# A decoder layer on one core: another block order, buffers cleared at the outset, and identity turns while inputs load

**Profile.** How to read it: one execution, slowest core, us unless ns; L and a number is a source line. 1 busy time by engine, 2 the same in 40 slices (tenths; PEclk the granted TensorE clock), 3 DMA queues, 4 the chain that set the end, 5 groups by cost and what they waited for, 6 DMA issues and landing times.

```text
span 304.9 us, 4830 instructions
## 1 busy us (share of the span) xinstructions
PE 255.8 (84%) x1474; PEld 132.7 (44%) x1474; DVE 252.8 (83%) x577; ACT 236.2 (77%) x367; POOL 68.0 (22%) x88
## 2 busy tenths in 40 slices
PE   3999868997899999879699799967979899993990
PEld 1443224333344455333334265525546736681470
DVE  2399999999999998998988788998899798743532
ACT  4499689859999998898948998999884467932732
POOL 5287210653513004530000020050000150003001
PEclk9999999999999999999969999999999999997697
DMA  6999000000000000000000000000001000010101
GB/s 192 291 225 196 25 1 2 10 12 12 6 13 4 9 12 0 0 2 8 11 5 12 2 4 0 2 10 11 14 2 37 0 1 3 2 34 0 35 2 34
DMA packets 18533, 9.48 MB, mean 31 GB/s; under 512 B 2757, under 2 KB 18508, under 8 KB 18508
## 3 DMA queue, kind: packets, MB, share of 16 engines
q1 hardware_dynamic: 18448, 9.16, 13.3%
q10 hardware_dynamic: 60, 0.02, 0.0%
HBM read 7.07 MB, written 1.05 MB: 27 GB/s over the span
## 4 chain that ended last, share of the span: by engine, by line
ACT 32%; PE 30%; DVE 18%; issue 15%; POOL 2%; DMA 2%; ACTq 0%; DVEq 0%; SPq 0%; POOLq 0%
PE bank L473 7%; PE bank L644 4%; PE bank L607 4%; ACT r L1061 4%; PE bank L492 3%; PE bank L556 3%; ACT probT L1024 3%; ACT prob L1017 3%; DVE h_buf L1516 2%; ACT q_buf L1005 2%; ACT hs L1086 2%; DVE h_buf L1491 2%; PE bank L530 2%; ACT iv_buf L995 2%; DVE q_buf L1500 2%
## 5 line engine op out<-in xcount | busy, mean ns | idle before, releaser
L473 PE MATMUL bank<-xT,waiv_sb 128*128 128x512 f32 x192 | 97.2, 622 | 11.0 <-DVE iv_buf L1482 4.2
L473 PEld LDWEIGHTS bank<-xT,waiv_sb 128*128 128x128 f32 x192 | 34.0, 194 | 51.9 <-issue 31.2
L336 POOL TENSOR_SCALAR a_buf<-a_buf 128x512 f32<-128x512 f32 x32 | 28.9, 903 | 102.0 <-ACT a_buf L986 100.6
L1491 DVE TENSOR_TENSOR_SCAN h_buf<-a_buf,restart 128x520 f32<-128x520 f32 x32 | 40.4, 1262 | 9.2 <-POOL a_buf L336 9.1
L1516 DVE TENSOR_TENSOR_SCAN h_buf<-a_buf,q_buf 128x520 f32<-128x520 f32 x32 | 40.3, 1261 | 0.1
L343 POOL TENSOR_TENSOR rstd<-ve,minus_half 128x4 f32<-128x4 f32 x12 | 15.6, 1300 | 106.3 <-DVE less L1571 106.0
L492 PE MATMUL bank<-h_buf,wmix_sb 128*128 128x512 f32 x64 | 32.7, 602 | 0.0
L1061 ACT ACTIVATE r<-r,drop,rstd 128x128 f32<-128x128 f32 x48 | 19.7, 481 | 15.5 <-POOL drop L346 15.5
L986 ACT ACTIVATE a_buf<-bank,vec 128x512 f32<-128x512 f32 x32 | 21.8, 687 | 9.3 <-PE bank L473 7.1
L607 PE MATMUL bank<-attnT,w_sb 128*128 128x512 f32 (+1 forms) x40 | 23.7, 694 | 2.4 <-ACT attnT L1048 2.0
L556 PEld LDWEIGHTS bank<-v,probT 128*64 128x64 f32 x512 | 18.0, 140 | 16.5 <-issue 11.4
(11 more groups left out here) (202 smaller groups left out, 420.6 us busy)
## 6 DMA issues: line engine op xcount, KB each, us to landing
ctx_key<-in_ctx_dram SPq DMA_DIRECT2D x2, 1024.0 KB, 13.7
kexp<-cT SPq DMA_DIRECT2D x128, 8.0 KB
waiv_sb<-in_L_attn_W_aiv_dram SPq DMA_DIRECT2D x4, 384.0 KB, 5.8
x_nat<-in_x_dram SPq DMA_DIRECT2D x4, 256.0 KB, 7.0
ctx_nat<-in_ctx_dram SPq DMA_DIRECT2D x4, 256.0 KB, 4.0
out_dram<-r SPq DMA_DIRECT2D x4, 256.0 KB, 2.3
wmix_sb<-in_L_attn_W_mix_dram SPq DMA_DIRECT2D x1, 512.0 KB, 6.9
w_sb<-in_L_ffn_rW_dram SPq DMA_DIRECT2D x2, 256.0 KB
```

What stands on the lines that cost most here:

```text
L336: nc.gpsimd.tensor_scalar(seqs(a_buf, ct), seqs(a_buf, ct), 1.0, TINY, ALU.min, ALU.max).then_inc(a_clamped, 1)
L473: nc.tensor.matmul(held(what, g * CT + ct)[:, :], waiv_sb[:, part, ct * P:(ct + 1) * P], xT[:, g * TOK:(g + 1) * TOK], start=True, stop=Tr ...
L1491: nc.vector.tensor_tensor_scan(h_buf[:, ct, :], a_buf[:, ct, :], restart[:, :], 0.0, ALU.mult, ALU.add).then_inc(g_made, 1)
```

**Starting point.**

- time, median of 3 (lowest to highest): 306.73 us (305.71 to 309.19)
- the profiled execution: its time / its span: 306.72 us / 304.9 us
- mean granted TensorE clock: 0.967
- busy TensorE / VectorE / ScalarE / GpSimd: 255.8 / 252.8 / 236.2 / 68.0 us
- chain that ended last: ScalarE 32%, TensorE 30%, VectorE 18%, issue 15%

**Computes.**

```python
aiv = x @ W_aiv                                   # 128 -> 3 * 1024
a_proj, i_proj, v = jnp.split(aiv, 3, axis=-1)
a, i = jax.nn.sigmoid(a_proj + decay_bias), jax.nn.sigmoid(i_proj)
signal = jnp.sqrt(jnp.maximum(1.0 - a * a, 1e-08)) * (i * v)
h = _chunked_scan(a, signal)                      # h[t] = a[t] * h[t-1] + signal[t], limited where decay is tiny
x = layernorm(x + h @ W_mix + b_mix)
score = einsum('bhqd,bhkd->bhqk', q, k) / sqrt(8) # q from x, k and v from ctx; masked
x = layernorm(x + ((softmax(score) @ v) @ Wp.T + bp) * mask)
logits = x @ routing_W.T + expert_bias            # 8 experts, the best 2 weighed by sqrt(softplus)
hdn = silu(x @ rW1[e] + rb1[e])                   # 64 wide, each expert, and one shared expert
x = layernorm(x + shared + sum_e(cf[e] * (hdn @ rW2[e] + rb2[e])))
```

**Patch.**

- The buffers `kexp` are cleared by VectorE and `v2` by GpSimd, both before the recurrence begins.
- TensorE turns the identity matrix four times (`warm_up`) after turning the first inputs, four times between `turn_x2(3)` and `logits(3)`, and four times at the very end, behind the last residual.
- The weights of the projections load in five parts (1, 1, 2, 2, 2 blocks) instead of four of 2 blocks.
- Every engine's list of calls has another order, with other banks and other waits for them. VectorE's small constants (`stage_b_constants`) move from behind `decay(0, 2)` to behind `state(0, 7)`, and ScalarE's list has 53 table loads where it had 61.
- Stages B and C are written over `CHUNKS`, each here a whole group of 4 tiles, so the shapes of their instructions stay.

```diff
@@ sync
-            for n in range(4):
-                cols = slice(n * REC // 4, (n + 1) * REC // 4)
-                sp.dma_start(waiv_sb[:, :, cols], w3[:, :, cols]).then_inc(waiv_in[n], 16)
+            for n, (first, last) in enumerate(WAIV_PARTS):      # ((0, 1), (1, 2), (2, 4), (4, 6), (6, 8))
+                part = slice(first * P, last * P)
+                sp.dma_start(waiv_sb[:, :, part], w3[:, :, part]).then_inc(waiv_in[n], 16)
@@ gpsimd
-            def spaces():
-                for n in range(2):
-                    nc.gpsimd.memset(kexp[n][:, :, :, :], 0.0).then_inc(kexp_cleared, 1)
-                for n in range(2):
-                    step(nc.gpsimd.memset(v2[n][:, :, :, :], 0.0))
...
+            for n in range(2):
+                step(nc.gpsimd.memset(v2[n][:, :, :, :], 0.0))
+                step(nc.gpsimd.memset(v2[n][0:S, :, :, DK:VC], 1.0))
+                last = nc.gpsimd.memset(v2[n][S:P, :, :, VC + DK:2 * VC], 1.0)
...
             clamp(0, 3)
-            spaces()
             clamp(0, 4)
...
-            values2(0, behind=(a_clamped, 12))
-            inverse_root(1, 0)
             clamp(1, 4)
             clamp(1, 5)
             clamp(1, 6)
+            values2(0, behind=(a_clamped, 15))
+            root_group(0)
@@ tensor
+            def warm_up(n, to, after=None):
+                if n == 0:
+                    pe.wait_ge(ident_made, 1)
+                emptied(after)
+                for t in range(TG):
+                    nc.tensor.transpose(tile(bank[to], t), ident[:, :], ident[:, :])
...
             prep(0)
+            warm_up(0, 6)
             project_i(0, 0)
             prep(1)
-            project_a(0, 0)
-            project_a(0, 1, after=(prep_copied, 1))
+            project_a(0, 0, after=(prep_copied, 1))
+            project_a(0, 1)
+            project_a(0, 2, after=(i_made, 1))
+            project_a(0, 3)
             project_v(0, 0)
...
+            turn_x2(3, after=(attn_made, 16))
+            warm_up(1, 3, after=(hw_made, 9))
+            logits(3, after=(res_made[3], 3))
...
             experts_out(3, 5)
+            warm_up(2, 5, after=(res_made[3], 4))
@@ vector
             nc.vector.memset(pads(restart[:, :]), GSTART).then_inc(dve_const, 1)
+            for n in range(2):
+                nc.vector.memset(kexp[n][:, :, :, :], 0.0).then_inc(kexp_cleared, 1)
             dve.wait_ge(dve_const, DVE_CONSTS)
...
-            stage_b_constants()
...
             state(0, 7)
-            gate_input(1, 1)
...
+            stage_b_constants()
```

More of the change, by code:

```diff
@@ L149, in decoder_layer @@
         key_in = sem("key_in")
-        waiv_in = [sem(f"waiv_in{n}") for n in range(4)]
+        WAIV_PARTS = ((0, 1), (1, 2), (2, 4), (4, 6), (6, 8))
+        waiv_in = [sem(f"waiv_in{n}") for n in range(len(WAIV_PARTS))]
         vec_in, small_in = sem("vec_in"), sem("small_in")
@@ L200, in decoder_layer @@
         BANKS = {
[L201 to L218, removed]
+            "prep": "2764526234503",
+            "za": "26505174535572730741131234701774",
+            "zi": "56726063264047761533510470250077",
+            "zv": "11302147632642314766462114177521",
+            "mix": "1223",
+            "turned": "1732",
+            "x1": "7355",
+            "scores": "32764305413041562064201060541214",
+            "probs": "40061300633430431152624705662727",
+            "values": "7476631564660507",
+            "attn": "3105",
+            "out": "7636",
+            "x2": "4537",
+            "logits": "2774",
+            "hidden": "57367472753163042360",
+            "cf": "3174",
+            "spread": "0504525436727147",
+            "y": "6145",
         }
@@ L468, in project @@
                     pe.wait_ge(prep_copied, 1)
-                    pe.wait_ge(waiv_in[ct // 2], 16)
+                    pe.wait_ge(waiv_in[[n for n, (first, last) in enumerate(WAIV_PARTS) if first <= ct < last][0]], 16)
                 elif ct == 0:
@@ L559, in values, with turn_attn, out_proj @@
                 last.then_inc(pv_ready, 1)
-            def turn_attn(g, after=None):
-                pe.wait_ge(attn_made, (g + 1) * TG)
+            def turn_attn(c, after=None):
+                pe.wait_ge(attn_made, tiles_to(c))
                 emptied(after)
-                for t in range(TG):
-                    last = nc.tensor.transpose(tile(held("attn", g), t), attn[:, t, :], ident[:, :])
+                for t in range(CHUNKS[c][1]):
+                    last = nc.tensor.transpose(tile(held("attn", c), t), attn[:, slots(c).start + t, :], ident[:, :])
                 last.then_inc(attn_turned, 1)
-            def out_proj(g, after=None):
-                if g == 0:
+            def out_proj(c, after=None):
+                wide = CHUNKS[c][1]
+                if c == 0:
                     pe.wait_ge(bp_step, 2 * PART - 1 + PART)
@@ L573, in out_proj @@
                 emptied(after)
-                nc.tensor.matmul(held("out", g)[:, :], three[:, :], bp_bf[:, None, :].to_broadcast([ROWS, TG, D]),
+                nc.tensor.matmul(held("out", c)[:, 0:wide * P], three[:, :], bp_bf[:, None, :].to_broadcast([ROWS, wide, D]),
                                  start=True, stop=False, skip_group_check=True)
-                pe.wait_ge(attnT_made, g + 1)
-                for t in range(TG):
-                    last = nc.tensor.matmul(tile(held("out", g), t), tile(attnT, t), wpT[:, :], start=False, stop=True,
+                pe.wait_ge(attnT_made, c + 1)
@@ L579, in out_proj, with turn_x2 @@
+                for t in range(wide):
+                    last = nc.tensor.matmul(tile(held("out", c), t), tile(attnT[:, cols(c)], t), wpT[:, :], start=False, stop=True,
                                             skip_group_check=True)
                 last.then_inc(wp_ready, 1)
-            def turn_x2(g, after=None):
+            def turn_x2(c, after=None):
                 emptied(after)
-                for t in range(TG):
-                    pe.wait_ge(xn_made[2], g * TG + t + 1)
-                    last = nc.tensor.transpose(tile(held("x2", g), t), x2[:, t, :], ident[:, :])
+                for t in range(CHUNKS[c][1]):
+                    pe.wait_ge(xn_made[2], CHUNKS[c][0] + t + 1)
+                    last = nc.tensor.transpose(tile(held("x2", c), t), x2[:, slots(c).start + t, :], ident[:, :])
@@ L587, in turn_x2, with logits @@
                 last.then_inc(x2_turned, 1)
-            def logits(g, after=None):
-                if g == 0:
+            def logits(c, after=None):
+                if c == 0:
                     pe.wait_ge(prep_copied, prep_at("rw"))
-                pe.wait_ge(x2T_made, g + 1)
+                pe.wait_ge(x2T_made, c + 1)
                 emptied(after)
-                for t in range(TG):
-                    last = nc.tensor.matmul(held("logits", g)[:, t * E:(t + 1) * E], tile(x2T, t), rwT[:, :],
+                for t in range(CHUNKS[c][1]):
+                    last = nc.tensor.matmul(held("logits", c)[:, t * E:(t + 1) * E], tile(x2T[:, cols(c)], t), rwT[:, :],
@@ L610, in turn_cf @@
-            def turn_cf(g, after=None):
-                pe.wait_ge(cf_made, g + 1)
+                nc.tensor.matmul(held("hidden", c * (MT + 1) + m)[0:width, 0:CHUNKS[c][1] * P], w1_sb[:, m * P:m * P + width],
+                                 x2T[:, cols(c)], start=True, stop=True).then_inc(hid_ready, 1)
+            def turn_cf(c, after=None):
+                pe.wait_ge(cf_made, c + 1)
                 emptied(after)
-                for t in range(TG):
-                    last = nc.tensor.matmul(held("cf", g)[0:ROWS, t * P:(t + 1) * P], cf_part[:, t, :], ident_bf[:, :],
-                                            start=True, stop=True)
+                for t in range(CHUNKS[c][1]):
+                    last = nc.tensor.matmul(held("cf", c)[0:ROWS, t * P:(t + 1) * P], cf_part[:, slots(c).start + t, :],
+                                            ident_bf[:, :], start=True, stop=True)
@@ L635, in experts_out @@
                 else:
-                    pe.wait_ge(hw_made, g * MT + part - 1)
-                for t in range(TG):
+                    pe.wait_ge(hw_made, c * MT + part - 1)
+                for t in range(CHUNKS[c][1]):
                     if part == 0:
-                        lhsT, rhs = tile(cfT, t), b2_bf[:, :]
+                        lhsT, rhs = tile(cfT[:, cols(c)], t), b2_bf[:, :]
                     elif part == 1:
-                        lhsT, rhs = tile(hs[0:HID, MT, :], t), w2_sb[0:HID, MT, :]
+                        lhsT, rhs = tile(hs[0:HID, MT, cols(c)], t), w2_sb[0:HID, MT, :]
@@ L642, in experts_out @@
                     else:
-                        lhsT, rhs = tile(hw[:, part - 2, :], t), w2_sb[:, part - 2, :]
-                    last = nc.tensor.matmul(tile(held("y", g), t), lhsT, rhs, start=(part == 0 and t == 0),
+                        lhsT, rhs = tile(hw[:, part - 2, cols(c)], t), w2_sb[:, part - 2, :]
```

(155 more changed lines are left out.)

1394 lines of the change are left out of this document (637 added, 757 removed).

**Effect.** The edit saved 3.5% of the run time.

The changed kernel takes 296.17 us in the median (295.19 to 297.53), against 306.73 us: a ratio of 0.9648 with a 95% interval from 0.9579 to 0.9718, 10.5 us less. Its profiled execution took 296.03 us and has a span of 294.2 us (304.9 before), at a mean granted clock of 0.959 (0.967 before).

The account below looks back on a forecast made before the run. The prediction took VectorE to bound the kernel through the first half. Its terms, 4 (clearing) + 0.5 (start) + 2 (table loads) + 0.5 (block order) = 7 us, took 306.7 to 299.7 us, range 293.5 to 305.5.

Parts of the forecast that it names:

- The clearing: Recurrence start: without kexp and v2 clearing beside them, VectorE's small constants, 8.2 us, need an estimated 4; about 4 us back.
- that queue: Recurrence start, GpSimd: four clamps that queued behind the clearing come free too; no size given.
- The start: Kernel start: first weight part half as large and gate a ahead of others, worth perhaps 0.5 us.
- nothing that matters: Kernel start: identity turns delay the projections by nothing that matters, since the weights arrive later.
- The table loads: ScalarE: 53 table loads instead of 61, eight times 1.28 us; not the bound for most, so 2 us of 10.
- The block order: Between 140 and 260 us: new order fills a little of VectorE's idle time, but gives and takes; 0.5 us.
- The end: Last 45 us, VectorE working 20.47: a chain of short steps whose matmuls, copies and normalising steps keep their sizes.

**Why the prediction was right on the side and the size of the whole, and wrong on where it comes from.**

The forecast was 299.7 us within 293.5 to 305.5, from a sum of 7 us. Measured were 296.17 us against 306.73, ratio 0.9648. The main cause is that VectorE, the engine that bounds the kernel up to its last recurrence scan, idles 11.5 us less up to there (23.5 us before, 12.0 after) for the same 209 us of work. About half of that, 5.7 us, is gained ahead of the first scan, where the buffers are now cleared and the scan starts 2.1 us earlier; 6.0 us are waits behind 100 us (12.0 before, 6.0 after) that the new block order ends. With the order alone (clearing, weights and turns as before) VectorE idled 3.7 us there and the last state scan came 6.2 us earlier. How the 10.5 us divide is less sure: with the order alone the span was 4.8 us shorter (300.1 against 304.9), but the timed ratio, 0.9914 (0.9864 to 0.9964), gives 2.6 us (1.1 to 4.2). The start parts (clearing, weights, turns) hold the rest: 5.9 us by the spans, about 8 by the ratios.

- **The clearing, forecast at 4 us by small constants that drag beside it.** Right in mechanism: with the clearing alone moved in the old kernel, VectorE's small constants shrank from 8.2 to 4.3 us and one cast from 1.79 to 0.22 us. Right in size as far as the runs can tell: the ratio was 0.9864 (0.9773 to 0.9955), 4.2 us, and the one profiled execution's span fell by 2.2 us. But in the changed kernel this isn't how the clearing pays. The small constants were also moved, and that alone ends their drag: with the new order and the clearing left inside the recurrence they took 4.3 us. There the clearing put back costs 3.3 us of span (297.5 against 294.2), and by a queue: GpSimd's clamp of block 4 starts at 20.69 us behind the clearing, and VectorE waits 3.09 us for it. The forecast named that queue and gave it no price, so that 4 us came out near by luck. The Trainium skill, GPSIMD Engine Reference, in its specification table, says that GpSimd shares its SBUF interfaces with VectorE, with contention for VectorE instructions in a 2-port perf mode or with two SBUF inputs. The trace agrees in part. The casts were held (1.79 us beside a GpSimd memset, 0.22 us without), but an 81x128 addition with two SBUF inputs took 0.29 us beside a memset and without; 128x512 products with two SBUF inputs took 1.02 to 1.10 us beside GpSimd's clamps and 0.66 to 0.69 otherwise, beside a memset too.
- **The start, forecast at 0.5 us, with "nothing that matters" for the identity turns.** Too low, and wrong on the turns. The first scan came 2.1 us earlier. Without the turns it starts at 11.57 us (0.8 us earlier than before) instead of 10.27, because the passes of the first gate projections come every 0.86 us instead of every 0.43. Two other profiles with the turns have it at 10.68 and 11.01 us, so they are worth 0.6 to 1.3 us there. They delayed nothing, as forecast, though not for the reason given: the first projection waited for ScalarE's copy of the turned input (5.45 us with the turns, 5.57 without) and no longer for the weights. I asked whether the turns delay the projections, and not what TensorE had done before them. What this is worth at the end isn't settled: 296.46 us without the turns, 296.17 with them.
- **The table loads, forecast at 2 us of 10.** Wrong as a term of a sum. Eight loads added to the new order cost 7 us (303.08 us, ratio 0.9892), six left out of the old order gave nothing that could be measured (ratio 1.0024, 0.9958 to 1.0091), and seven left out, with one gate moved behind two silus, gave a kernel of 309.56 us at best, beside 306.51 of the kernel before, with a wait of 5.3 us on ScalarE in a profile where TensorE's clock was 0.50 for 3 us of it. Their price depends on where they stand.
- **The block order, forecast at 0.5 us.** Mis-sized. The order on trial here had the 53 loads and the moved constants in it, so its 2.6 us by the ratio (1.1 to 4.2), 4.8 by the span, stand beside 0.5 + 2 = 2.5 and a share of the clearing's 4. What failed is the size of the waits that it ends. I judged it by its list, which can't be read for time, and so put down nearly nothing. VectorE's idle time between 100 us and the last state (12.0 us) was the bound of what fewer waits can give there; half of it was given. The order alone left only 3.7 us of it, at a clock of 1.00 throughout. In the changed kernel 6.0 us were left, of which 2.9 are two waits (1.7 us for the attention's values and 1.2 for the experts' output) in a stretch where TensorE's granted clock was 0.50 and its 32 products with the values took 1.90 us; the order alone waited 0.4 us for the same values. So the 2.3 us between the two need not come from the start parts: the lower clock lies there in one profile and not in the other.
- **The end, forecast unchanged.** Nearly so: 73.3 us from the last state scan to the end, 72.3 before. The four identity turns between the last `turn_x2` and `logits` change nothing to be seen: the granted clock of TensorE over the last 22 us is 0.81 with them and was 0.81 without, in the kernel before. No run leaves these turns alone out.

The sum fell short by 3.5 us. By the spans both halves were too low (5.9 against 4.5 for the start parts, 4.8 against 2.5 for order and loads); by the ratios nearly all of it lies in the start parts (about 8 against 4.5). That the total came within the range owes something to luck, since the table loads and the clearing do not act as the terms that the sum took them for.

The Trainium skill, ScalarE: Activation LUTs, section "Table sets: the hidden batching unit", advises to batch activation calls by set. By its section "What ACT_TABLE_LOAD costs" a load is about 1283 ns; the trace agrees (1.28 us). The runs here bound the advice: in this kernel batching alone gained at most 1.3 us for six loads. The new order of all engines, which also batches, did gain, and how much of that is the batching wasn't tried apart.

What stays open: the parts of the order (banks, TensorE's list, VectorE's list, fewer loads) weren't tried one by one, so the order's gain is shown only for the order as a whole. The early weights weren't tried alone; with the turns they hold 2.6 us of span, about 6 us by the ratios (at least 2.2). Why the clock was lower in most executions of the order alone isn't known either.

**What to carry to other kernels.**

Put buffer clearing where both engines are idle anyhow, before the pipeline starts, and look for VectorE instructions that are several times longer than their twins: here a cast of 1.79 us beside one of 0.22 pointed at 4 us. Where the bounding engine idles 12 us in a stretch, give a new order of the blocks a share of that idle time in the sum, not a token half microsecond. When two parts of a change both end the same drag (the constants moved, the clearing moved), count it once. Don't price table loads on ScalarE by their length: add some and take some away, since eight more cost 7 us in one order and six fewer gave nothing measurable in the other. And before a few microseconds between two profiles are put down to a cause, compare the granted clock of the stretch.

**What the runs showed of the hardware that was not expected.**

- Matmul passes of 128x512 in float32 come every 0.86 us at the start, then every 0.43 us. The profile's granted clock reads 1.00 from 8 to 12 us in the kernels before and after alike, though the passes there differ by two; so the slow start was to be read here from the spacing of passes alone. Four turns of the identity at 4.55 to 5.6 us moved the change of pace from after 11.4 us (before) or 10.5 us (without the turns) to before 8 us. It varies without any edit: among kernels without the turns it came between about 9.5 and 12.9 us, and in the other two profiles with them by 8.4 and 8.7 us. The Trainium skill, TensorE: Matmul & The Clock Gate, Part 1, gives the array two clocks, 1.2 and 2.4 GHz, with the slower one after idleness; a factor of two in the spacing agrees.
- Beside GpSimd's memsets VectorE's casts aren't slowed in proportion but held until the memset is over. Three constants of different sizes, a cast of 128x32 at 18.38 us, a reduction of 81x81 at 18.46 and a cast of 128x128 at 18.60, took 1.88, 1.80 and 1.71 us and so ended together at 20.3, as the first of the two memsets ended; in the changed kernel, with no memset beside them, they took 0.16, 0.22 and 0.20. The 81x128 cast after them ended at 22.14 us, the second memset at 22.06.
- A GpSimd memset of 128x2048 float32 took 2.05 us on average beside VectorE's constants (4.10 for two) and 1.78 beside recurrence work (3.55 for two); VectorE does the same in 1.76.
- A table load in a busy list costs ScalarE its 1.28 us and hardly more: in the kernel before, loads start at 201.65 and 203.59 us with one root of 0.63 us between them.
